# Two quantised projections: fp32 blocks transposed, the rounding constant taken off on the way out of PSUM

### What is the reference?

```python
def activation_quant(x):
    scale = 127.0 / jnp.clip(jnp.max(jnp.abs(x), axis=-1, keepdims=True), 1e-05, None)
    y = jnp.clip(jnp.round(x * scale), -128, 127) / scale
    return x + jax.lax.stop_gradient(y - x)

def bitlinear(x, w):
    x_q = activation_quant(x)
    w_q, scale = weight_quant(w)
    out = jnp.einsum('bsd,hd->bsh', x_q, w_q)
    return out * scale

def _L1_ffn_ref(x, w1, w2):      # x: (16, 128, 256), w1: (1024, 256), w2: (256, 1024)
    return bitlinear(new_gelu(bitlinear(x, w1)), w2)

x = x + _L0_xattn_ref(_layernorm(x, axis=-1), ctx_512, ctx_512)      # A
x = x + _L0_ffn_ref(_layernorm(x, axis=-1), ...)                     # B
x = x + _L1_xattn_ref(_layernorm(x, axis=-1), ctx_512, ...)          # C
x = x + _L1_ffn_ref(_layernorm(x, axis=-1), L1_ffn_w1, L1_ffn_w2)    # D
```

### What was edited?

The rows stay fp32 with the rounding constant in them until they have been transposed; the instruction that copies the transposed block out of PSUM takes the constant off and writes bf16. The separate subtract-and-clip instructions go. The divisor of the first quantisation comes from the raw maximum and the square root of the variance, on two small VectorE instructions in place of four, and GpSimd computes that root and, later, the scale that D2 needs. The lists of all four engines and the places of the idle matmuls are written anew (TensorE's, ScalarE's and GpSimd's lists are not shown; 43 idle matmuls become 38).

```diff
 ROUND = 12582912.0
+LEAST = 1e-5 / 127.0
...
     "vector": """
-        A0/0 Z/0 A0n/0 KS/0 A0/1 A1l/0 A0n/1 K1/0 A1l/1 K2/1 A2.0/0 A2.1/0 A2.2/0 A2.3/0 A2.0/1 A2.1/1 A2.2/1 A3.0/1
-        A5.0/0 A2.3/1 A3.1/1 A3.2/1 A6.0/0 A6.1/0 B0/0 A5.0/1 B0n/0 A5.1/1 A6.0/1 A6.1/1 B2/0 B0/1 K2/0 B2s/0 B3/0 B0n/1
-        S1.0/0 B1/1 S1.1/0 B5.1/0 B4/0 B2/1 B2s/1 B6/0 C0/0 B3/1 C0n/0 S2/0 C1/0 B4/1 C2/0 SF1.0/0 SF2.0/0 SF2.1/0
-        SF1.1/0 B6/1 C0/1 C4.0/0 C0n/1 C4.1/0 C5.1/0 C2/1 K3.1/1 SF1.2/0 C3.0/1 SF1.3/0 SF2.2/0 C4.0/1 C8/0 C4.1/1 C10/0
-        C5.1/1 D0/0 D0m/0 D0n/0 SF2.3/0 C8/1 D2.0/0 C9/1 D2.1/0 D2c.0/0 C10/1 D0/1 D0m/1 D2c.1/0 D0n/1 D2d.0/0 D2d.1/0
-        D2.0/1 D2.1/1 D2c.0/1 D2c.1/1 D2d.0/1 D2d.1/1 D3.1/1 D4/0 D4/1
+        A0/0 Z/0 A0n/0 KS/0 A0/1 A1l/0 A0n/1 K2/1 K1/0 A1l/1 A2.0/0 A2.1/0 A3.0/0 A2.2/0 A2.3/0 A2.0/1 A2.1/1 A2.2/1
+        A3.0/1 A2.3/1 A3.1/1 A6.0/0 A3.3/1 A6.1/0 B0/0 B0n/0 B1/0 A6.0/1 A6.1/1 K2/0 B2/0 B0/1 B2s/0 B3/0 B0n/1 B1/1
+        B5.0/0 S1.0/0 S1.1/0 B4/0 B5.1/0 SF1.0/0 B2/1 SF1.1/0 B2s/1 SF1.2/0 B6/0 C0/0 B3/1 C0n/0 B5.0/1 B5.1/1 B4/1 C1/0
+        B5.2/1 C2/0 B6/1 C0/1 C0n/1 S2/0 C4.0/0 C4.1/0 C2/1 C5.1/0 C3.0/1 C3.1/1 SF2.0/0 C4.0/1 C4.1/1 C5.0/1 C8/0
+        SF1.3/0 C9/0 SF2.1/0 C10/0 D0/0 SF2.2/0 C8/1 D0m/0 SF2.3/0 D0n/0 C10/1 D0/1 D0m/1 D2.0/0 D2.1/0 D0n/1 D2c.0/0
+        D2c.1/0 D2.0/1 D2d.0/0 D2.1/1 D2d.1/0 D2c.0/1 D2c.1/1 D2d.0/1 D2d.1/1 D4/0 D3.1/1 D4/1
         """,
 }
 
 
 FILL = """
-    K2/1:16 A1.0/0:1 A2.0/0:2 C9/0:2 D1/1:16 D2.0/1:1 D3.1/0:4 D3.1/1:1
+    K2/1:16 A1.0/0:1 A2.0/0:3 C8/1:2 C10/1:1 D2.0/0:2 D1/1:8 D2.0/1:2 D3.0/0:3
     """
...
             def D1(s, u):
-                turn(s, yq[u], identb, "yq")
+                turn(s, xn["D"][u], ident, "yq")
...
-                    last = transpose(bf(ps)[:, k * P:(k + 1) * P], gq[u][:, o:o + P], identb[:])
+                    last = transpose(ps[:, k * P:(k + 1) * P], z[u][:, o:o + P], ident[:])
...
+            def integers(s, dst, src, name):
+                op(dst, src, ACT.Identity, bias=unround[:]).then_inc(S[name][s.tile], 1)
...
             def D1(s, u):
                 ps = s.read()
-                copied(s, yT[u][:].rearrange("p c t -> p (c t)"), ps[:].bitcast(BF16)[:, 0:D], "yT")
+                integers(s, yT[u][:].rearrange("p c t -> p (c t)"), ps[:, 0:D], "yT")
...
             def D3(s, u, b):
                 ps = s.read()
-                copied(s, gT[u][:, 4 * b:4 * b + 4, :].rearrange("p k t -> p (k t)"), ps[:].bitcast(BF16)[:, 0:BANK], f"gT{b}")
+                integers(s, gT[u][:, 4 * b:4 * b + 4, :].rearrange("p k t -> p (k t)"), ps[:], f"gT{b}")
...
+            chain(g.memset(unround[:], -ROUND))
             g.tensor_copy(identb[:], ident[:]).then_inc(once["idents_set"], 1)
             chain(g.memset(half[:], -0.5), wait=False)
+            chain(g.memset(plus[:], 0.5), wait=False)
             chain(g.memset(eps[:], EPS))
 
...
-                    s.wait("mv", "ABCD".index(stage) + 1)
+                    s.wait("mv", "ABC".index(stage) + 1)
                     chain(g.tensor_tensor(var[stage][u][:], mv[stage][u][:, 1:2], eps[:], ALU.add))
                     g.tensor_tensor(rstd[stage][u][:], var[stage][u][:], half[:], ALU.pow).then_inc(S["rstd"][u], 1)
                 return part
+
+
+            def D0(s, u):
+                d, q = var["D"][u][:], qs1[u]
+                s.wait("mv", 4)
+                chain(g.tensor_scalar(d, mv["D"][u][:, 1:2], LEAST * LEAST, EPS * LEAST * LEAST, ALU.mult, ALU.add))
+                g.tensor_tensor(q[:, 4:5], d, plus[:], ALU.pow).then_inc(S["rstd"][u], 1)
+                chain(g.tensor_tensor(rstd["D"][u][:], d, half[:], ALU.pow))
+                s.wait("mv", 5)
+                chain(g.tensor_tensor(q[:, 0:1], q[:, 3:4], rstd["D"][u][:], ALU.mult))
+                g.tensor_scalar(q[:, 2:3], q[:, 0:1], LEAST / 127.0, LEAST, ALU.mult, ALU.max).then_inc(S["rstd"][u], 1)
...
+            def integers(s, dst, src, name):
+                v.tensor_scalar(dst, src, ROUND, None, ALU.subtract).then_inc(S[name][s.tile], 1)
...
             def D0m(s, u):
                 s.wait("mv", 4)
                 chain(v.tensor_scalar(xn["D"][u][:], X[u][:], mv["D"][u][:, 0:1], None, ALU.subtract))
-                chain(v.tensor_reduce(qs1[u][:, 3:4], xn["D"][u][:], FREE, ALU.max, apply_absolute_value=True))
+                v.tensor_reduce(qs1[u][:, 3:4], xn["D"][u][:], FREE, ALU.max, apply_absolute_value=True).then_inc(S["mv"][u], 1)
 
 
             def D0n(s, u):
                 x, q = xn["D"][u][:], qs1[u]
+                s.wait("mv", 5)
                 s.wait("rstd", 4)
-                chain(v.tensor_tensor(q[:, 0:1], q[:, 3:4], rstd["D"][u][:], ALU.mult))
-                chain(steps(q))
-                chain(v.tensor_tensor(q[:, 1:2], q[:, 1:2], rstd["D"][u][:], ALU.mult))
-                chain(v.tensor_scalar(x, x, q[:, 1:2], ROUND, ALU.mult, ALU.add))
-                v.tensor_scalar(yq[u][:], x, ROUND, 127.0, ALU.subtract, ALU.min).then_inc(S["yq"][u], 1)
+                chain(v.tensor_scalar(q[:, 5:6], q[:, 3:4], 1.0 / 127.0, q[:, 4:5], ALU.mult, ALU.max))
+                chain(v.reciprocal(q[:, 1:2], q[:, 5:6]))
+                v.tensor_scalar(x, x, q[:, 1:2], ROUND, ALU.mult, ALU.add).then_inc(S["yq"][u], 1)
 
             def D2(s, u, b):
                 ps = s.read()
+                s.wait("rstd", 5)
...
             def D2d(s, u, b):
                 s.wait("g2")
                 cols = slice(b * BANK, (b + 1) * BANK)
-                chain(v.tensor_scalar(z[u][:, cols], z[u][:, cols], qs2[u][:, 1:2], ROUND, ALU.mult, ALU.add))
-                v.tensor_scalar(gq[u][:, cols], z[u][:, cols], ROUND, 127.0, ALU.subtract, ALU.min).then_inc(S["gq"][u], 1)
+                v.tensor_scalar(z[u][:, cols], z[u][:, cols], qs2[u][:, 1:2], ROUND, ALU.mult, ALU.add).then_inc(S["gq"][u], 1)
```

More of the change, by code:

```diff
@@ L90 @@
     "tensor": """
[L91 to L99, removed]
+        K2/1@7 K1/0@4 A1.0/0@0 A1.1/0@6 A2.0/0@4 A1.0/1@7 A2.1/0@0 A1.1/1@6 A3.0/0@2 A2.2/0@4 A4.0/0@0 A2.0/1@6 A2.3/0@2
@@ new lines @@
+        A3.1/0@4 A3.2/0@5 A4.1/0@2 A2.1/1@0 A3.3/0@4 A2.2/1@6 A4.2/0@2 A3.0/1@5 A4.3/0@0 A5.0/0@4 A2.3/1@6 A4.0/1@2
+        A5.1/0@0 A3.1/1@5 A6.0/0@1 A3.2/1@6 A4.1/1@2 A3.3/1@4 A6.1/0@5 A4.2/1@6 A4.3/1@0 K2/0@4 A5.0/1@3 A5.1/1@2 B1/0@0
+        A6.0/1@7 A6.1/1@5 B2/0@0 B3/0@2 B4/0@4 S1.0/0@0 B5.0/0@7 B5.1/0@2 B1/1@6 S1.1/0@3 B2/1@6 B3/1@0 B5.2/0@4
+        B6.0/0@3 B6.1/0 B4/1@6 B5.0/1@0 B5.1/1@2 K3.0/0@5 C1/0@4 B6.0/1@0 B5.2/1@2 C2/0@6 K3.1/0@7 B6.1/1 C3.0/0@2
+        S2/0@6 C3.1/0@7 K3.0/1@1 C4.0/0@4 C1/1@7 C4.1/0@2 C2/1@7 C5.0/0@0 K3.1/1@6 C5.1/0@5 C3.0/1@3 C6.0/0@0 C3.1/1@6
@@ L100 @@
+        C4.0/1@2 C6.1/0@4 C4.1/1@6 C7.0/0@0 C7.1/0 C5.0/1@1 C8/0@0 C5.1/1@4 C6.0/1@2 C9/0@7 C6.1/1@0 C10/0@7 C7.0/1@5
+        C7.1/1 C8/1@2 C9/1@2 C10/1@5 D1/0@4 D2.0/0@6 D2.1/0@1 D1/1@4 D2.0/1@1 D2.1/1@2 D3.0/0@3 D3.1/0@7 D4/0@2 D3.0/1@6
+        D3.1/1@1 D4/1@5
         """,
     "scalar": """
-        A1h/0 K2/1 A1h/1 A1.0/0 A1.1/0 A1.0/1 A1.1/1 A3.0/0 A3.1/0 A4.0/0 A4.1/0 A3.2/0 A3.3/0 A4.2/0 A4.3/0 A4.0/1
-        A5.1/0 A4.1/1 A3.3/1 A4.2/1 A4.3/1 B1/0 K2/0 S1.0/0 B2/0 S1.1/0 B3/0 B5.0/0 B4/0 B2/1 S2.0/0 S2.1/0 B5.2/0 B3/1
@@ L104 @@
-        B4/1 B5.0/1 B5.1/1 C2/0 K3.0/0 B5.2/1 K3.1/0 C3.0/0 C3.1/0 K3.0/1 C1/1 C5.0/0 C2/1 C6.0/0 C6.1/0 C3.1/1 C7/0
-        C9/0 C5.0/1 C6.0/1 C6.1/1 C7/1 D1/0 D2.0/0 D2.1/0 G/0 D1/1 D2.0/1 D2.1/1 D3.0/0 D3.1/0 D3.0/1
+        A1h/0 K2/1 A1h/1 A1.0/0 A1.1/0 A1.0/1 A1.1/1 A4.0/0 A3.1/0 A3.2/0 A4.1/0 A3.3/0 A4.2/0 A4.3/0 A5.0/0 A4.0/1
+        A5.1/0 A3.2/1 A4.1/1 A4.2/1 A4.3/1 A5.0/1 A5.1/1 K2/0 S1.0/0 B2/0 S1.1/0 B3/0 B4/0 S2.0/0 B2/1 S2.1/0 B5.2/0
+        B3/1 B4/1 C2/0 K3.0/0 K3.1/0 C3.0/0 C3.1/0 K3.0/1 C1/1 C2/1 C5.0/0 K3.1/1 C6.0/0 C6.1/0 C7/0 C5.1/1 C6.0/1
@@ L106 @@
+        C6.1/1 C7/1 C9/1 G/0 D1/0 D2.0/0 D2.1/0 D1/1 D2.0/1 D2.1/1 D3.0/0 D3.1/0 D3.0/1
         """,
     "gpsimd": """
-        Z2/0 A0/0 A0/1 A2.0/0 Z0/0 A2.1/0 A2.2/0 A2.3/0 A2.0/1 KV/0 K3/1 A2.1/1 A2.2/1 A2.3/1 B0/0 SA1/0 B0/1 SQ1.0/0
-        SQ1.1/0 SQ1.2/0 Z1/0 SA2/0 C0/0 K3/0 SQ2.0/0 SQ1.3/0 SQ2.1/0 SQ2.2/0 C0/1 C4.0/0 C4.1/0 C4.0/1 SQ2.3/0 C4.1/1
-        D0/0 D0/1
+        Z0/0 A0/0 A0/1 A2.0/0 A2.1/0 KV/0 A2.2/0 A2.3/0 A2.0/1 A2.1/1 Z1/0 A2.2/1 A2.3/1 B0/0 Z2/0 SA1/0 B0/1 K3/1 K3/0
@@ L111 @@
+        SQ1.0/0 SQ1.1/0 SQ1.2/0 C0/0 SQ1.3/0 SA2/0 C0/1 SQ2.0/0 C4.0/0 C4.1/0 C4.0/1 C4.1/1 SQ2.1/0 SQ2.2/0 SQ2.3/0 D0/0
+        D0/1
         """,
     "vector": """
-        A0/0 Z/0 A0n/0 KS/0 A0/1 A1l/0 A0n/1 K1/0 A1l/1 K2/1 A2.0/0 A2.1/0 A2.2/0 A2.3/0 A2.0/1 A2.1/1 A2.2/1 A3.0/1
-        A5.0/0 A2.3/1 A3.1/1 A3.2/1 A6.0/0 A6.1/0 B0/0 A5.0/1 B0n/0 A5.1/1 A6.0/1 A6.1/1 B2/0 B0/1 K2/0 B2s/0 B3/0 B0n/1
-        S1.0/0 B1/1 S1.1/0 B5.1/0 B4/0 B2/1 B2s/1 B6/0 C0/0 B3/1 C0n/0 S2/0 C1/0 B4/1 C2/0 SF1.0/0 SF2.0/0 SF2.1/0
@@ L180, in build @@
         half = sb("minus_half", [P, 1])
+        plus = sb("plus_half", [P, 1])
         eps = sb("eps", [P, 1])
```

(12 more changed lines are left out.)

### What does the profiler show before the change?

How to read it: one execution, slowest core, us unless ns; L and a number is a source line. 1 busy time by engine, 2 the same in 40 slices (tenths; PEclk the granted TensorE clock), 3 DMA queues, 4 the chain that set the end, 5 groups by cost and what they waited for, 6 DMA issues and landing times.

```text
span 103.0 us, 1915 instructions; the slowest of 8 cores (100.4 to 103.0 us)
## 1 busy us (share of the span) xinstructions
PE 89.7 (87%) x675; PEld 53.6 (52%) x675; DVE 83.3 (81%) x201; ACT 57.4 (56%) x95; POOL 34.5 (34%) x78
## 2 busy tenths in 40 slices
PE   2999679999999999999999969899999785966760
PEld 1346455424347444874749858678767433422430
DVE  3796899927847896999998998939986869899971
ACT  5035998836879842595406775687534675015320
POOL 5512053811020091498995940510071200200000
PEclk9999998558999999999999999999999999999998
DMA  2658989999991000000000000000000000000002
GB/s 65 95 116 190 201 156 289 265 286 316 266 313 58 0 0 0 0 0 6 0 0 0 6 0 0 0 0 0 6 0 0 10 0 0 0 0 0 0 0 102
DMA packets 7945, 7.08 MB, mean 69 GB/s; under 512 B 960, under 2 KB 7872, under 8 KB 7936
## 3 DMA queue, kind: packets, MB, share of 16 engines
q1 hardware_dynamic: 7936, 6.96, 25.9%
HBM read 6.70 MB, written 0.26 MB: 68 GB/s over the span
## 4 chain that ended last, share of the span: by engine, by line
PE 63%; DVE 23%; ACT 7%; issue 3%; POOL 1%; POOLq 0%; DVEq 0%
PE pair L513 15%; PE pair L300 6%; PE pair L543 6%; PE pair L494 5%; PE pair L438 4%; PE pair L474 3%; PE pair L483 3%; PE pair L569 3%; PE pair L565 3%; DVE neg_maxA L1079 2%; PE pair L617 2%; DVE qscale L1191 2%; PE pair L464 2%; ACT PA L706 2%; PE pair L433 2%
## 5 line engine op out<-in xcount | busy, mean ns | idle before, releaser
L300 PE MATMUL pair<-onesb 128*128 128x512 bf16 x43 | 13.0, 445 | 3.5 <-POOL identb L805 2.0
L706 ACT ACTIVATE PA<-pair 128x1024 f32<-128x1024 f32 x12 | 12.0, 1024 | 5.1 <-PE pair L483 2.8
L300 PEld LDWEIGHTS pair<-onesb 128*128 128x128 bf16 x43 | 4.4, 110 | 9.9 <-issue 3.2
L1079 DVE TENSOR_REDUCE neg_maxA<-pair 128x8 f32<-128x1024 f32 x8 | 9.3, 1215 | 0.3 <-PE pair L464 0.3
L543 PE MATMUL pair<-w2T,PA 128*128 128x256 f32 x36 | 8.5, 381 | 0.0
L729 ACT ACTIVATE tB<-pair,route_half 128x128 f32<-128x128 f32 x16 | 4.6, 370 | 6.0 <-PE pair L513 6.0
L513 PE MATMUL pair<-w1T,xTB 128*128 128x512 f32 x16 | 7.5, 593 | 0.0
L513 PE MATMUL pair<-w3T,xTB 128*128 128x512 f32 x16 | 7.5, 592 | 0.0
L543 PEld LDWEIGHTS pair<-w2T,PA 128*128 128x128 f32 x36 | 6.7, 190 | 1.3 <-issue 0.5
L672 ACT ACTIVATE PA<-pair 128x512 f32<-128x512 f32 (+2 forms) x8 | 4.0, 517 | 5.7 <-PE pair L532 3.9
L672 ACT ACTIVATE QA<-pair 128x512 bf16<-128x512 bf16 (+1 forms) x9 | 6.7, 789 | 1.0 <-PE pair L474 0.7
(11 more groups left out here) (195 smaller groups left out, 212.9 us busy)
## 6 DMA issues: line engine op xcount, KB each, us to landing
w1T<-in_w1T SPq DMA_DIRECT2D x1, 1024.0 KB, 10.5
w3T<-in_w3T SPq DMA_DIRECT2D x1, 1024.0 KB, 13.7
w2T<-in_w2T SPq DMA_DIRECT2D x1, 1024.0 KB, 15.8
f<-in_f1T SPq DMA_DIRECT2D x1, 1024.0 KB, 11.1
f<-in_f2T SPq DMA_DIRECT2D x1, 1024.0 KB, 10.8
x<-in_x SPq DMA_DIRECT2D x2, 128.0 KB, 3.2
WqT<-in_WqT SPq DMA_DIRECT2D x1, 256.0 KB, 9.0
WoutT<-in_WoutT SPq DMA_DIRECT2D x1, 256.0 KB, 8.9
```

The costliest lines, as they stand in the source:

```text
L300: nc.tensor.matmul(self.banks(part)[:, 0:BANK], onesb[:], onesb[:].unsqueeze(1).broadcast_to([P, BANK // P, P]), start=True, stop=True)
L706: op(dst[:, 8 * j:8 * (j + 1), :], ps[:].rearrange("p (h t) -> p h t", t=P), ACT.Exp, scale=scale).then_inc(S[name][s.tile], 1)
L1079: v.tensor_reduce(nm, ps[:].rearrange("p (h t) -> p h t", t=P), FREE, ALU.max, negate=True).then_inc(S["maxA"][u], 1)
```

### What were the times without the change?

| | |
|---|---|
| three runs | 104.96, 103.35, 104.9 us (median 104.9) |
| profiled execution, its own time | 104.81 us |
| its span, first to last instruction, slowest core | 103.0 us (core 3; the cores: 100.4 to 103.0) |
| mean granted TensorE clock | 0.964 on core 3, 0.992 to 1.000 on the others |
| TensorE matmul, busy | 89.7 us (87%) |
| VectorE, busy | 83.3 us (81%) |
| ScalarE, busy | 57.4 us (56%) |
| GpSimd, busy | 34.5 us (34%) |
| chain that ended last | PE 63%, DVE 23%, ACT 7% |

### What was predicted before the run?

VectorE was taken to bound the last block, TensorE those ahead. About 2.0 us saved less some 0.15 for a fill: 104.9 - 1.9 gives 103.0, with clock room 102.6 us, between 100.6 and 104.6; 0.53 faster by over 2%.

### Did it help?

New time over old: 0.9685, so faster.

| | before | after |
|---|---|---|
| first chip, median | 104.87 us | 101.08 us |
| ratio after to before, first chip | | 0.9685, 95% interval [0.958, 0.979] |
| second chip, median | 103.21 us | 101.18 us |
| ratio after to before, second chip | | 0.9803, 95% interval [0.978, 0.982] |

The kernel became about 2% faster. In a part of the executions of the kernel before, its profiled one among them, TensorE of one core ran at half its clock for some 7 us and the time was 104.7 to 105.0 instead of 103.0 to 103.4 us, which makes the first chip's difference larger and its interval wide; from here on, unless it is said otherwise, cores at full clock in the stretch named are compared.

The account below looks back on a forecast made before the run.

Parts of the forecast that it names:

- VectorE sets the end in the last block, TensorE ahead of it: Waits from 86.7 us on are nearly all VectorE, tile 1 waiting behind tile 0's listed work; TensorE bounds the blocks ahead.
- 0.65 us less ahead of tile 1's first transposes, 0.15 more for fp32 transposes: Last block, tile 1: one 0.29 us subtract and two 0.18 us instructions go; two fp32 transposes cost 0.15 more than bf16.
- Tile 1's first rescaling 1.3 to 1.8 us earlier: Last block, VectorE: tile 0's two maxima move into tile 1's wait for matmuls, its rounding between tile 1's rescalings.
- Tile 0's rounding falls between tile 1's rescalings: Last block, VectorE: tile 0's rounding, holding VectorE from 91.34 to 93.06 us, moves there; no separate cost given.
- 0.37 us left at the end: Two 0.43 us subtracts go (0.86); four transposes rise 0.41 to 0.63 us, the PSUM copy 0.42 to 0.69.
- Sum in the last block, about 2.0 us: The earlier first rescaling of tile 1 and the 0.37 us left at the end, together about 2.0 us.
- The blocks ahead only get another order: Ahead of the last block, TensorE gets no less work, only another order; no saving was counted there.
- The start: A small GpSimd fill now ahead of the first idle matmul costs some 0.15 us.
- The clock: Granted clock dipped on the slowest core before (mean 0.964; undisturbed 100.4 against 103.0 us); room to go from 103.0 to 102.6.
- The strongest way to slower: Three 0.68 us weight-sign pieces and two tile 0 evictions delay tile 1's routing on VectorE: 107.2 us; slower over 2%: 0.06.

### Why the predicted saving came out and its path did not

The main cause of the measured gain: the change is worth about 2.0 us (ratio 0.980, 103.2 to 101.2 us). The new lists gain it ahead of the last block, and the shorter arithmetic keeps it from being lost there. Between the third block's statistics of tile 0 and of tile 1 lie 10.21 us in place of 12.38. With the new lists and the old arithmetic it is also 10.21 to 10.22 us, on every core, and with the new arithmetic and the old lists 12.37 to 12.39. In the last block the new lists hang tile 0's work onto tile 1's path: with the old arithmetic the block took tile 1 15.53 us (15.16 on a core whose clock stayed full until its last microseconds) in place of 12.77, and the kernel was 1.0% slower than before. With the shorter arithmetic it takes 12.69. The new arithmetic with the old lists was 0.9% faster than before.

The figures that follow are of core 2, at full clock, from the chain that ended last. In the last block before, start and length on the chain of the last instruction of tile 1's rounding, of its first rescaling, and of the last instruction of its second divisor:

```profile
88.39 0.29 DVE yq L1179
...
90.40 0.67 DVE PA L1184
...
93.59 0.17 DVE qscale L1163
```

After, the second of tile 0's rescalings, and then the same three of tile 1:

```profile
84.91 0.74 DVE PA L1205
...
86.00 0.35 DVE xnD L1199
...
88.17 0.15 DVE PA L1205
...
92.10 0.17 DVE qscale L1184
```

- **VectorE sets the end in the last block, TensorE ahead of it.** Right for the last block. Ahead of it TensorE did not bound everything: it waited 0.95 us for VectorE's copies of tile 0's query parts.
- **0.65 us less ahead of tile 1's first transposes, 0.15 more for fp32 transposes.** Right: the small instructions and the rounding took 1.44 before and 0.79 us after, the transposes 0.29 and 0.44.
- **Tile 1's first rescaling 1.3 to 1.8 us earlier, because tile 0's maxima and roundings leave its way.** This is the step that failed. The rescaling comes 2.23 us earlier, but 1.70 of that are there before the last block begins, and only 0.53 arise in it (from 5.89 to 5.36 us behind the statistics, which start at 84.51 and 82.81). The sum took out what leaves tile 1's way and left out what the new list puts there: tile 0's two rescalings, 1.40 us, now stand between tile 1's maximum and its rounding; before, they stood ahead of tile 1's statistics. Tile 0's two subtracts, 0.86 us, were worth less there, too: with the old lists, the new arithmetic brought the first rescaling 0.70 us earlier and not the 1.36 that 0.65 - 0.15 + 0.86 make, as VectorE then waited 0.99 us for tile 1's products.
- **Tile 0's rounding falls between tile 1's rescalings.** Named, but not charged: from the first rescaling to the end of the second divisor tile 1 takes 4.10 us where it took 3.36.
- **0.37 us left at the end.** Nearly right: from the second divisor to the last rescale 3.52 before, 3.23 us after, 0.29 less.
- **Sum in the last block, about 2.0 us.** Measured: 0.53 - 0.74 + 0.29, 0.08 us.
- **The blocks ahead only get another order.** The term that was missing: the prediction put the new order there at nothing, and it gave the 2.17 us of the third block. About 1.05 of them are VectorE's two copies of tile 0's query parts: they took 1.45 and 1.38 us while GpSimd ran its passes over the weights, and take 0.43 and 0.42 now that these passes lie elsewhere. Cutting two of these passes short in the kernel before brought the copies to 0.43 us, and the third block's interval to 11.33. The Trainium skill says of such a pair (SBUF — State Buffer, section "Who interferes with whom") that VectorE and GpSimd share a port pair under an exclusive lock, that an operation of VectorE with two inputs in SBUF contends with a GpSimd instruction that reads SBUF, and that a cast can contend as well, in a mode that uses two ports. The trace agrees: with two idle passes put there in the kernel after, the copy they covered, a cast, ended 0.28 us after the second pass, at 1.24 us. The other 1.1 us fits what the new list of TensorE puts behind tile 1's second block, the product for the second weight's scale (0.45 us) and one set of tile 0's transposes (0.62); that is read off the lists and the chains, and no run separates it.
- **The start.** The added fill moved the first idle matmul from 1.99 to 2.13 us, as the 0.15 said; whether that reaches the end no run shows.
- **The clock.** The sum started from 104.9 us, in which one core had run at half clock for some 7 us, and the prediction allowed 0.4 us for that (103.0 to 102.6). It was worth about 1.7 us: the kernel before takes 103.0 to 103.2 us on the second chip without it and 104.8 to 104.9 with it. From 103.2 the same 1.9 us would have given 101.3, and 101.1 to 101.2 was measured.
- **The strongest way to slower.** The weight-sign pieces ahead of tile 1's routing cost nothing to be seen: from 37 to 64 us the chain of the kernel after, on core 2, is TensorE's. TensorE's wait between 55 and 61 us in the kernel before, to which the prediction tied them, was the 0.95 us for tile 0's query parts; tile 1's routing had ended at 47.5 us there. Its 107.2 us gives no price for the two evictions: the three pieces alone make 2.04 of the 2.3 us.

That the sum's 2.0 us met the measured 2.0 is luck, a coincidence of two errors: of 2.0 us expected in the last block 0.08 came, and the 1.70 us ahead of it, on the core followed here, were not expected at all. Counted from the second block, which leaves out the start that differs from core to core, the gain ahead of the last block is 2.4 us on every core.

### What carries over to other kernels?

When a change brings new lists, add up for each tile what the new list puts into its way as well as what it takes out, from one milestone to the next; an instruction that leaves one tile's path here stands in another's there. A VectorE instruction that takes three times its usual length at the same shape is a sign to look at what runs beside it; here, shortening the GpSimd passes or moving them brought the time back. Shorter arithmetic on the engine that is last pays only as far as the next engine's work; with the old order 0.5 us of some 2 us of instructions removed came through.

### What did the hardware show that was not expected?

- A small VectorE instruction was held up as well: one of 128x8 fp32 (L1113 of the kernel before) took 2.19 us beside a GpSimd pass of 2.35 us over 128x1024, where its twin in the kernel after took 0.17.
- TensorE's granted clock fell to half (1.2 GHz) on one core of the kernel before, from about 17.0 to 23.9 us. TensorE had been busy 3.43 of 4 us there from 12 to 16 us; three other cores of the same execution had 3.42 in that stretch and stayed at 2.4 GHz. Why the one and not the others is open.
- With the new lists and the old arithmetic the clock fell near the end on every core. On core 0 TensorE was busy 1.98 of 4 us from 88 to 92 us and 2.28 of 4 in the next four, in which it fell; the last eight products took 1.87 us there and 1.03 us in the kernel after.
